# A reordered attention step: score pairs around both value products, context projections last

### Which function is being tuned?

```python
# per batch: x (256, 256) -> latents, ctx (256, 192); 4 heads of 64
xn = layernorm(ctx) * ln_x_g + ln_x_b
ln = layernorm(layernorm(x)) * ln_l_g + ln_l_b
q = ln @ Wq.T
kv = concat([xn @ Wkv.T, ln @ Wlkv.T], axis=1)      # 512 keys: context, latents
k, v = kv[..., :256], kv[..., 256:]
qn = rmsnorm(q, qn_g) * 64 ** -0.5                  # per head
kn = rmsnorm(k, kn_g)
attn = softmax(where(full_mask, qn @ kn.T, -max))
x = x + (attn @ v) @ Wo.T + bo
x = x + ffn(layernorm(x))                           # light branch + routed heavy branch
```

### Which lines change?

Only the order of calls changes, on TensorE, VectorE, ScalarE and GpSimd; every called function stays as it is. TensorE now starts a step at the latent transposes of batch t + 2 and ends it with the third score pair, context and value projections of batch t + 2 and the fourth score pair. Both value products of batch t stand in step t, behind the second score pair of batch t + 1. The latent, context and value projections run one step further ahead than before where they stood first in a step, and the loop's tail and the places of the one-time weight preparations move along.

```diff
--- before.py
+++ after.py
@@ -481,52 +481,49 @@
 
 
             def step(t):
-                weighted_values(t - 1, 0)
-                prob_transposes(t - 1, 6)
-                prob_transposes(t - 1, 7)
-                project_qk(t + 1, 1)
-                weighted_values(t - 1, 1)
-                if t == -1:
-                    pe.wait_ge(wctx_lo_s, 1)
-                project_ctx(t + 1, 0)
-                scores(t, 4)
-                project_ctx(t + 1, 1)
-                project_v(t + 1)
+                lat_transposes(t + 2)
+                prob_transposes(t, 0)
+                q_transposes(t + 1)
                 if t == 1:
                     pe.wait_ge(wo_lo_s, 1)
                 out_projection(t - 1, kind_bank["y"])
-                lat_transposes(t + 2)
-                prob_transposes(t, 0)
-                scores(t, 6)
-                q_transposes(t + 1)
+                ctx_transposes(t + 2)
+                k_transposes(t + 1, 0)
+                k_transposes(t + 1, 1)
                 prob_transposes(t, 1)
-                k_transposes(t + 1, 0)
-                ctx_transposes(t + 2)
                 prob_transposes(t, 2)
-                prob_transposes(t, 3)
-                k_transposes(t + 1, 1)
                 if t == B - 1:
                     z_transposes(0, 0, first=True)
+                if t == -2:
+                    pe.wait_ge(wlat_lo_s, 1)
+                project_qk(t + 2, 0)
+                prob_transposes(t, 3)
+                if t == B - 1:
                     z_transposes(0, 1, first=True)
                 scores(t + 1, 0)
                 prob_transposes(t, 4)
+                prob_transposes(t, 5)
+                if t == B - 1:
+                    pe.wait_ge(w_lo_s, 6)
+                    pe.wait_ge(s_masked, 8 * B + 2)
+                    hidden(0, 0)
+                project_qk(t + 2, 1)
+                prob_transposes(t, 7)
+                prob_transposes(t, 6)
+                scores(t + 1, 2)
+                weighted_values(t, 0)
+                weighted_values(t, 1)
+                scores(t + 1, 4)
                 if t == -2:
-                    pe.wait_ge(wlat_lo_s, 1)
-                project_qk(t + 2, 0)
-                prob_transposes(t, 5)
-                scores(t + 1, 2)
+                    pe.wait_ge(wctx_lo_s, 1)
+                project_ctx(t + 2, 0)
+                project_ctx(t + 2, 1)
+                project_v(t + 2)
+                scores(t + 1, 6)
 
             pe.wait_ge(vecs_in, 16)
             for t in range(-2, B):
                 step(t)
-            pe.wait_ge(w_lo_s, 6)
-            weighted_values(B - 1, 0)
-
-            pe.wait_ge(s_masked, 8 * B + 2)
-            hidden(0, 0)
-            prob_transposes(B - 1, 6)
-            prob_transposes(B - 1, 7)
-            weighted_values(B - 1, 1)
             hidden(0, 1)
             out_projection(B - 1, bank[2])
             ffn(0, first=True)
@@ -690,51 +687,52 @@
             dve.tensor_scalar(neg_gqk[:, :], neg_gqk[:, :], -float(DH) ** -0.5, None, ALU.mult).then_inc(setup_v, 1)
 
             def step(t):
-                inverse_sums(t, 0)
+                probT_even(t - 1, 4)
+                ctx_high(t + 1)
+                if t == -1:
+                    dve.wait_ge(wctx_hi_s, 1)
+                    dve.tensor_sub(wctx_lo[:, :, :], wctx_raw, wctx_hi[:, :, :].bitcast(F32)).then_inc(wctx_lo_s, 1)
                 moments(t + 2)
+                probT_even(t - 1, 6)
+                mask_and_min(t, 2)
                 mask_and_min(t, 3)
                 square_sums_lat(t + 1)
                 normalise(t + 2)
                 if t == -2:
                     dve.wait_ge(wlat_hi_s, 1)
                     dve.tensor_sub(wlat_lo[:, :, :], wlat_raw, wlat_hi[:, :, :].bitcast(F32)).then_inc(wlat_lo_s, 1)
+                mask_and_min(t, 4)
+                inverse_sums(t, 0)
+                mask_and_min(t, 5)
                 oT_low(t - 1)
-                mask_and_min(t, 4)
-                mask_and_min(t, 5)
-                inverse_sums(t, 2)
-                square_sums_ctx(t + 1)
-                scale_lat(t + 1)
-                inverse_sums(t, 4)
-                residual(t - 1, kind_bank["y"])
-                if t == B - 1:
-                    z_tiles(0)
-                probT_even(t, 0)
-                lat_high(t + 2)
-                mask_and_min(t, 6)
-                mask_and_min(t, 7)
-                qT_low(t + 1)
-                kT_low(t + 1, 0)
-                mask_bias(t + 1)
-                probT_even(t, 2)
-                ctx_high(t + 2)
-                if t == -2:
-                    dve.wait_ge(wctx_hi_s, 1)
-                    dve.tensor_sub(wctx_lo[:, :, :], wctx_raw, wctx_hi[:, :, :].bitcast(F32)).then_inc(wctx_lo_s, 1)
-                mask_and_min(t + 1, 0)
-                mask_and_min(t + 1, 1)
-                kT_low(t + 1, 1)
-                inverse_sums(t, 6)
-                probT_even(t, 4)
                 if t == -1:
                     dve.wait_ge(wo_hi_s, 1)
                     dve.tensor_sub(wo_lo[:, :, :], wo_raw, wo_hi[:, :, :].bitcast(F32)).then_inc(wo_lo_s, 1)
                     dve.wait_ge(rows_in, 16)
                     dve.tensor_reduce(rt_sum[:, :], row_b[:, 3, :], AX_X, ALU.add).then_inc(setup_v, 1)
-                mask_and_min(t + 1, 2)
+                if t == -1:
+                    mask_bias(0)
+                scale_lat(t + 1)
+                inverse_sums(t, 2)
+                square_sums_ctx(t + 1)
+                mask_and_min(t, 6)
+                mask_and_min(t, 7)
                 if t == B - 1:
-                    zT_low(0, first=True)
+                    z_tiles(0)
+                probT_even(t, 0)
+                lat_high(t + 2)
+                qT_low(t + 1)
+                residual(t - 1, kind_bank["y"])
+                inverse_sums(t, 4)
                 residual_stats(t - 1)
-                probT_even(t, 6)
+                kT_low(t + 1, 0)
+                inverse_sums(t, 6)
+                probT_even(t, 2)
+                kT_low(t + 1, 1)
+                mask_and_min(t + 1, 0)
+                mask_and_min(t + 1, 1)
+                if t > -2:
+                    mask_bias(t + 2)
 
             def z_tiles(g):
                 for j in range(4):
@@ -878,6 +876,9 @@
 
             for t in range(-2, B):
                 step(t)
+            probT_even(B - 1, 4)
+            zT_low(0, first=True)
+            probT_even(B - 1, 6)
             oT_low(B - 1)
             h_low(0, 0)
             residual(B - 1, bank[2])
@@ -1020,37 +1021,37 @@
             act.copy(cred[:, 0:1], vk[:, 0:1]).then_inc(pt_odd, 1)
             act.copy(cred[:, 1:2], vk[:, 0:1]).then_inc(gelu_done, 3)
             def step(t):
-                kT_high(t, 0)
-                cT_out(t + 1)
-                if t == -1:
-                    act.wait_ge(wctx_in, 16)
-                    act.copy(wctx_hi[:, :, :], wctx_raw).then_inc(wctx_hi_s, 1)
-                probT_odd(t - 1, 3)
                 exponentials(t - 1, 6)
                 exponentials(t - 1, 7)
+                cT_out(t + 1)
+                kT_high(t, 0)
                 kT_high(t, 1)
+                probT_odd(t - 1, 1)
+                probT_odd(t - 1, 3)
                 probT_odd(t - 1, 5)
                 exponentials(t, 0)
                 qk_out(t + 1, 0)
+                qk_out(t + 1, 1)
+                if t == -1:
+                    act.wait_ge(wo_in, 16)
+                    act.copy(wo_hi[:, :, :], wo_raw).then_inc(wo_hi_s, 1)
                 exponentials(t, 1)
                 probT_odd(t - 1, 7)
                 exponentials(t, 2)
-                qk_out(t + 1, 1)
                 oT_high(t - 1)
                 exponentials(t, 3)
+                exponentials(t, 4)
                 kv_out(t + 1, 0)
                 kv_out(t + 1, 1)
-                exponentials(t, 4)
+                exponentials(t, 5)
                 latent_values(t + 1)
-                exponentials(t, 5)
                 lnT_out(t + 2)
+                if t == -2:
+                    act.wait_ge(wctx_in, 16)
+                    act.copy(wctx_hi[:, :, :], wctx_raw).then_inc(wctx_hi_s, 1)
                 if t == -1:
                     act.wait_ge(setup_v, 2)
                 qT_high(t + 1)
-                probT_odd(t, 1)
-                if t == -1:
-                    act.wait_ge(wo_in, 16)
-                    act.copy(wo_hi[:, :, :], wo_raw).then_inc(wo_hi_s, 1)
                 if t in (0, 1):
                     prepare_weights(t)
                     prepare_weights(2 + t)
@@ -1086,9 +1087,10 @@
                     zT_high(g + 1)
 
 
-            probT_odd(B - 1, 3)
             exponentials(B - 1, 6)
             exponentials(B - 1, 7)
+            probT_odd(B - 1, 1)
+            probT_odd(B - 1, 3)
             zT_high(0, first=True)
             probT_odd(B - 1, 5)
             gelu(0, 0, True)
@@ -1194,22 +1196,22 @@
```

(20 more changed lines are left out.)

### What did one profiled run look like?

How to read it: one execution, slowest core, us unless ns; L and a number is a source line. 1 busy time by engine, 2 the same in 40 slices (tenths; PEclk the granted TensorE clock), 3 DMA queues, 4 the chain that set the end, 5 groups by cost and what they waited for, 6 DMA issues and landing times.

```text
span 633.2 us, 11280 instructions
## 1 busy us (share of the span) xinstructions
PE 579.4 (92%) x3828; PEld 464.4 (73%) x3828; DVE 498.4 (79%) x1301; ACT 383.2 (61%) x804; POOL 340.1 (54%) x373
## 2 busy tenths in 40 slices
PE   1698898988988999999999998899999999999997
PEld 0466666767767777767767766679898888999986
DVE  3677797988988999999999988667989767455454
ACT  3468766776776777767777676546444445455452
POOL 2657878879879779778878876431101101010000
PEclk9989999999998999999999999899999999999999
DMA  8400101101101101101100000000000020000010
GB/s 308 144 23 13 35 2 34 35 2 33 34 2 35 34 1 34 35 1 35 34 2 2 0 1 2 1 1 1 1 1 1 1 99 11 25 33 0 33 35 33
DMA packets 20032, 18.26 MB, mean 29 GB/s; under 512 B 5136, under 2 KB 18960, under 8 KB 19984
## 3 DMA queue, kind: packets, MB, share of 16 engines
q1 hardware_dynamic: 19696, 17.04, 8.5%
q10 hardware_dynamic: 288, 0.60, 0.3%
HBM read 13.45 MB, written 4.19 MB: 28 GB/s over the span
## 4 chain that ended last, share of the span: by engine, by line
PE 47%; DVE 32%; POOL 12%; ACT 4%; issue 3%; DMA 1%; SPq 0%; DVEq 0%; ACTq 0%; POOLq 0%
PE bank L440 16%; PE bank L424 16%; DVE prob L626 7%; POOL rr L1154 4%; PE bank L264 4%; DVE dot_terms L675 3%; DVE probT L633 3%; POOL ss L1152 3%; PE bank L387 3%; POOL kc L1160 2%; DVE zT_lo L651 2%; PE bank L372 2%; DVE ss L596 2%; PE bank L349 2%; DVE ln L574 2%
## 5 line engine op out<-in xcount | busy, mean ns | idle before, releaser
L1167 POOL TENSOR_SCALAR prob<-prob,rden 128x512 f32<-128x512 f32 x128 | 91.7, 726 | 36.8 <-DVE rden L639 36.8
L1075 ACT ACTIVATE prob<-bank,vecs_sb 128x512 f32<-128x512 f32 x72 | 49.7, 690 | 90.4 <-PE bank L424 89.8
L1226 POOL TENSOR_TENSOR x_all<-x_all,row_b 128x1024 f32 x8 | 19.4, 2429 | 142.4 <-DVE qk L741 142.4
L757 DVE TENSOR_TENSOR h_lo<-prob,h_hi 128x512 fp32r<-128x512 f32 x72 | 56.7, 789 | 49.3 <-ACT h_hi L1080 48.2
L991 ACT ACTIVATE prob<-prob,mn 128x512 f32<-128x512 f32 x128 | 93.4, 733 | 3.1 <-DVE mn L626 3.1
L626 DVE CUSTOM_DVE_ANT_0 prob<-bank,maskb 128x512 f32<-128x512 f32 x128 | 83.7, 682 | 4.9 <-PE bank L264 4.6
L440 PE MATMUL bank<-w_hi,h_hi 128*128 128x256 f32 x288 | 82.8, 288 | 0.5 <-ACT h_hi L1080 0.5
L440 PE MATMUL bank<-w_hi,h_lo 128*128 128x256 f32 x288 | 81.4, 283 | 0.0
L440 PE MATMUL bank<-w_lo,h_hi 128*128 128x256 f32 x288 | 81.2, 282 | 0.0
L372 PE MATMUL bank<-vecs_sb,prob 128*128 128x128 f32 x512 | 75.9, 282 | 3.2 <-DVE probT L633 2.2
L1154 POOL TENSOR_TENSOR rr<-ss,neg_half 128x16 f32<-128x16 f32 (+1 forms) x32 | 74.4, 2325 | 2.7
(11 more groups left out here) (156 smaller groups left out, 1511.4 us busy)
## 6 DMA issues: line engine op xcount, KB each, us to landing
x_all<-in_x SPq DMA_DIRECT2D x16, 256.0 KB, 2.8
out<-x_all SPq DMA_DIRECT2D x7, 512.0 KB, 3.0
c_in<-in_ctx_in SPq DMA_DIRECT2D x16, 192.0 KB, 2.9
x_all<-in_w SPq DMA_DIRECT2D x2, 1152.0 KB, 11.7
c_in<-in_ctx_in SPq DMA_DIRECT2D x16, 64.0 KB, 3.0
sq<-in_w_lat SPq DMA_DIRECT2D x1, 768.0 KB, 7.0
row_b<-in_rows ACTq DMA_DIRECT2D x1, 512.0 KB, 6.0
prob<-in_w_ctx SPq DMA_DIRECT2D x1, 512.0 KB, 7.9
```

Source lines behind the costliest of these rows:

```text
L757: dve.tensor_tensor(h_lo[m % 3][:, :], h_raw[m % 3], h_hi[m % 3][:, :].bitcast(F32), ALU.subtract).then_inc(h_lo_s, 1)
L1075: act.activation(h_raw[m % 3], bank[4 + m % 3][:, :], ACT.Gelu, bias=vh[:, 4 + m:5 + m]).then_inc(gelu_done, 1)
L1167: pool.tensor_scalar(prob[:, u, :], prob[:, u, :], rden[:, u:u + 1], 1.0, ALU.mult, ALU.mult).then_inc(p_ready, 1)
```

### What were the times without the change?

| what | value |
|---|---|
| time, median of 3 runs | 634.5 us (634.15 to 635.93) |
| the profiled execution: time, span | 635.05 us, 633.2 us |
| PE busy | 579.4 us, 92% |
| PE weight loads busy | 464.4 us, 73% |
| VectorE (DVE) busy | 498.4 us, 79% |
| ScalarE (ACT) busy | 383.2 us, 61% |
| GpSimd (POOL) busy | 340.1 us, 54% |
| mean granted TensorE clock | 0.985 |

### What did the forecast say?

The prediction took VectorE's 22.3 us of work a step as the floor, with VectorE and TensorE nearly full. Some 7 us from weight steps and 3 us from the other ten gave 634.5 - 10 = 624.5 us, range 617 to 634 us.

### Faster or slower?

The edit saved 1.6% of the run time.

The kernel after takes 624.67 us (median of 4 runs, 623.47 to 626.36), the kernel before 634.74 us in the same comparison; the ratio is 0.9842 (95% interval 0.9826 to 0.9858), 1.6% faster. The profiled span falls from 633.2 to 623.4 us.

What follows compares the result with a forecast made beforehand.

Steps and rivals of the forecast that it cites:

- An early step loses time to the weight piece, some 7 of 11 us come back: GpSimd's key chain, six weight steps: about 11 us above late pace, some 7 us back; displaced 1.78 us may delay probability tiles.
- The other ten steps gain 0.3 us each, 3 us: Attention steps without a weight piece: can fall from 23.2 us towards 22.3 us; likely some 0.3 us each, 3 us.
- a cover for GpSimd's chain on TensorE: Output projection and context transposes between TensorE's query and key transposes give GpSimd's norms-to-key-scaling chain more cover; no separate size.
- VectorE's work is 22.3 us a step and no order can go below: Late attention steps: VectorE busy 24.95 of 26 us, so 22.3 us of work in a 23.2 us step, a floor.
- Filling and draining are even: Start and end of the attention pipeline: counted as even, no gain or loss.
- The sum: Whole kernel: some 7 us from weight steps plus 3 us from the others, 634.5 - 10 = 624.5 us.
- A recurring 1 us would give 645 us: TensorE's in-order queue waits 1 us in 16 steps, weight gain lost: about 645 us; slower overall given 0.13.

### Why the time was right and the sum behind it was not

The change only reorders the queues of an attention loop that takes one step per batch. Forecast were 624.5 us, measured 624.67 us against 634.74. The total is right because terms that were mis-sized cancel; that part is luck. Below, a batch's time is the moment when ScalarE starts on the high half of its attention output; the early steps are the seven from batch 0 to 7, and a late step is the mean of the six from batch 7 to 13. The fill is what comes before batch 0.

**The main cause of the gain** has two parts. Either one taken back costs most of the gain or all of it, and moved into the old order of the queues neither gives it.

- *The weight pieces out of the key chain.* GpSimd wrote a low part of a feed-forward weight between the context norms and the key scaling in six early steps (2.65 us twice, 1.28 us three times, 1.82 us once), and TensorE's key transposes waited for it. With the pieces put back there in the kernel after, it takes 633.19 us: some 8 of the 10.1 us of the gain are gone. Of the 7.0 us between the two profiled spans 5.9 lie in the early steps, which hold the pieces; 2.9 us behind them (a late step takes 22.57 us) and 1.9 us the other way in the fill stay unexplained. With the pieces moved away in the kernel before, nothing else touched, only 3.9 us are gained (631.25 us), as TensorE then waits for probability tiles behind the piece.
- *VectorE's gap in the key chain filled.* In the late steps of the kernel before, VectorE stood 0.87 us a step for the high half of the keys. The new order puts the residual statistics there, and TensorE's key transposes start 3.7 us ahead of the first score pair instead of 2.4 us, with three probability transposes and a projection between. A late step falls from 23.07 to 22.34 us. With the statistics taken out of the gap again, to a place ahead of the next masks, and GpSimd's operations on them moved out of the way, the late step is 23.39 us and the kernel takes 634.28 us, no better than the kernel before (ratio 1.0011, 0.9993 to 1.0029). With the statistics in the gap and all else in the old order, it is 24.3 us or more and the kernel takes 647.02 us: TensorE stands 1.80 us before the scores.

The two put-backs cost 1.3 and 1.7 per cent of the time, and the whole gain is 1.6, so they overlap and can't be read as shares. That the two moves need the rest of the new order was shown; that it is TensorE's order that they need is read from the 1.80 us wait, as TensorE's queue was never changed alone. Whether both value products in one run matter by themselves was not tried, nor a place for the statistics behind the masks, so the 23.39 us can hold a cost of the place ahead of them.

The wait for the scaled keys in the early steps of the kernel before, 64 to 236 us (engine, line, releaser: us in total, times, longest), which is 2.5 us in five times in the kernel after:

```profile
PEld bank L349 <- POOL kc L1160: 14.9, 7, 3.0
```

A part of the early loss was clock. In the kernel before TensorE ran at half clock for some 3 us each behind two of these waits, of 2.70 us and of 2.28 us. The first (TensorE's timeline, the idle time ahead in brackets; then windows with length, busy us of PE, PEld, DVE, ACT, POOL, granted clock, DMA share, GB/s):

```profile
77.51 0.44 PE L349 MATMUL bank<-vecs_sb,qk 128*128 128x128 f32 x2 [2.70 <-POOL kc L1160]
78.00:80.00 2.00, 2.00 (x12) 2.00 (x11) 1.18 (x2) 1.65 (x4) 2.00 (x3) 0.52 0.00 0
80.00:82.00 2.00, 2.00 (x12) 1.63 (x12) 1.93 (x4) 1.32 (x5) 2.00 (x4) 0.63 0.00 0
```

The two steps took 26.41 and 25.83 us at a mean clock of 0.94 and 0.93. In the kernel after all seven early steps show 1.00.

The waits of the kernel before in five late steps:

```profile
DVE zT_lo L651 <- ACT zT_hi L981: 4.3, 5, 0.9
...
PE bank L349 <- POOL kc L1160: 3.1, 5, 0.6
```

Those of the kernel after:

```profile
DVE prob L623 <- PE bank L264: 3.2, 7, 0.6
...
PE bank L349 <- POOL kc L1162: 3.0, 5, 0.7
```

VectorE's wait for the keys is gone; TensorE's wait for the scaled keys is not.

**Step by step.**

- *"An early step loses time to the weight piece, some 7 of 11 us come back."* The mechanism holds. By the forecast's kind of measure, the excess of the early steps over the late pace, it fell from 172.8 - 7 x 23.07 = 11.3 us to 163.2 - 7 x 22.34 = 6.8 us: 4.5 us back, not 7. The forecast did say why it could be less: the pieces delay probability tiles. In the kernel after the largest of TensorE's waits from 70 to 233 us is for these tiles. The forecast took the piece's 1.78 us from one step; the six take 1.27 to 2.65 us. It moved behind the key scaling, the latent low part and two probability tiles, not four. And the forecast put the whole excess down to the piece: it read a window at a clock of 0.93 and gave the clock no term.
- *"The other ten steps gain 0.3 us each, 3 us."* This term was mis-sized most. The late pace fell by 0.72 us a step (23.068 to 22.343 us), which is 13 x 0.725 = 9.4 us from batch 0 to 13 (in the early steps it is counted beside the excess above). The forecast named a cover for GpSimd's chain on TensorE as the reason. That wait hardly changed (3.1 us in five late steps, then 3.0); what went was VectorE's wait. The forecast didn't look at what stands in VectorE's queue between the context sums and the keys' low half.
- *"VectorE's work is 22.3 us a step and no order can go below."* Wrong as a rule. The same instructions took 109.74/115 x 23.07 = 22.0 us a late step before and 21.1 us after, 20.3 us in the variant with the statistics out. Some operations took more time beside one of GpSimd's (a layer norm 0.80 us in place of 0.40), and in the new order fewer of them meet. That this is what makes the late step shorter was not shown: putting one such meeting back left it at 22.42 us.
- *"Filling and draining are even."* Wrong: in the profiled executions batch 0 comes 5.9 us later, batches 13 to 15 take 1.8 us less. The 5.9 us are more than half of the net gain, but their size is not firm: with the latent scaling moved, which left the total the same within noise (624.32 us), batch 0 comes 2.6 us later than in the kernel before. What the trace shows of it, not tested by a run: in the fill TensorE waits 2.28 us for VectorE's third mask, which now stands behind the statistics for a later batch's layer norm, and it then runs at half clock for 6 us or so. Later ScalarE has 2.6 us of weight preparation and then four operations in front of the keys' high half; VectorE waits 4.20 us for that high half, and TensorE 2.32 us for the last of the four, the copy of the context transposes.
- *The sum*: 4.5 + 9.4 + 1.8 - 5.9 = 9.8 us, the difference of the two spans; forecast were 7 + 3 + 0 = 10.
- *"A recurring 1 us would give 645 us."* No such wait came in the kernel after: TensorE's waits in its late steps add up to 0.7 us a step. In the old order it did: the statistics in the gap gave a wait of 1.80 us before the scores and 647.02 us, and with the weight pieces moved as well the kernel took 656.88 us.

Three of these waits in the fill of the kernel after (timelines of TensorE and VectorE, the idle time ahead in brackets):

```profile
42.70 0.55 PE L264 MATMUL bank<-zT_hi,h_hi 64*128 64x512 f32 x1 [2.28 <-DVE mn L623]
...
59.17 0.47 PE L264 MATMUL bank<-wlat_hi,lnT_hi 128*128 128x512 f32 x1 [2.32 <-ACT cT L939]
...
59.53 0.69 DVE L648 TENSOR_TENSOR zT_lo<-bank,zT_hi 128x512 fp32r<-128x512 f32 x1 [4.20 <-ACT zT_hi L982]
```

### What carries over to other kernels?

In a loop in which several engines are nearly full, look for the chain of waits that runs through one step, and put work that it doesn't need into the gap where an engine stands in it; here a late step got 0.7 us shorter with that and the rest of the new order, while an engine's total of busy time told little (with the statistics out of the gap VectorE was busy for 20.3 us of a step of 23.39, in the kernel after for 21.1 of 22.34). A move on one engine has to come with the cover on the next one: the statistics in the gap without the other moves cost 11.9 us, while with them they belong to the gain. Count the fill of a skewed pipeline as a term of its own: here the first batch came 5.9 us later in the profiled execution. And look at the clock column of a slow window before its whole excess is put down to one wait.

### What did the runs show of the hardware?

VectorE and GpSimd instructions slow each other in these kernels when they meet. GpSimd's multiply and maximum on 128 x 8 elements takes 0.26 us in the kernel after and 1.26 us on average in the kernel before, where VectorE's 128 x 1024 product of two SBUF tensors ran at that time (in one step the product from 266.99 to 268.22 us, the small operation from 267.07 to 268.34); moving just that product back beside it in the kernel after made it 1.10 us. VectorE pays as well: its layer-norm instruction on 128 x 256 took 577 ns on average before and 405 after. One that met GpSimd's probability scaling in the kernel before:

```profile
262.74 0.80 DVE L574 TENSOR_SCALAR ln<-x_all,mv,rstd 128x256 f32<-128x256 f32 x1
...
262.70 0.70 POOL L1167 TENSOR_SCALAR prob<-prob,rden 128x512 f32<-128x512 f32 x1
```

The kernel before, groups by shape (line, engine, operation, tiles x count | busy us, mean ns | idle before):

```profile
L1152 POOL TENSOR_SCALAR ss<-ss 128x8 f32<-128x8 f32 x16 | 20.2, 1260 | 4.9 <-DVE ss L609 3.7
...
L574 DVE TENSOR_SCALAR ln<-x_all,mv,rstd 128x256 f32<-128x256 f32 x32 | 18.5, 577 | 1.8 <-POOL rstd L1125 1.8
```

The kernel after:

```profile
L1154 POOL TENSOR_SCALAR ss<-ss 128x8 f32<-128x8 f32 x16 | 4.2, 264 | 3.5 <-DVE ss L606 2.3
...
L571 DVE TENSOR_SCALAR ln<-x_all,mv,rstd 128x256 f32<-128x256 f32 x32 | 13.0, 405 | 1.8 <-POOL rstd L1127 1.8
```

The Trainium skill, page "SBUF — State Buffer", section "Who interferes with whom", says that a VectorE instruction with two SBUF inputs contends with a GpSimd instruction that reads SBUF, and that copies, casts and tensor-scalar operations can contend too, in modes in which whoever issues first holds the shared ports for its whole instruction. These rows agree: the small operation ended 0.12 us behind the product, and the layer norm took 0.40 us more beside the scaling.

TensorE's granted clock fell in the fill of the kernel after, behind the wait of 2.28 us: windows from 42 to 48 us (length, busy us of PE, PEld, DVE, ACT, POOL, granted clock, DMA share, GB/s), with 0.50 meaning 1.2 of 2.4 GHz; a matmul of 512 columns then took 0.63 us in place of 0.40. In the kernel before these windows show 1.00; its own half-clock stretches between batch 0 and 7 came behind TensorE's waits of 2.70 and 2.28 us for the keys.

```profile
42.00:44.00 2.00, 1.30 (x5) 1.14 (x6) 2.00 (x5) 1.55 (x6) 1.47 (x4) 0.74 0.00 0
44.00:46.00 2.00, 2.00 (x7) 1.16 (x5) 2.00 (x6) 0.11 (x2) 1.53 (x2) 0.50 0.04 8
46.00:48.00 2.00, 2.00 (x7) 1.52 (x6) 1.08 (x6) 1.49 (x5) 2.00 (x2) 0.50 0.66 158
```

The Trainium skill, page "TensorE: Matmul & The Clock Gate", section "What's actually happening", names two levels only, half and full; these windows agree, the 0.74 being a mean over a window in which it changed.
